# A selective-scan kernel: the stages ahead of each scan in one block, three state buffers, and ScalarE's scan program without its loop

## Chip, cores and metric

The kernel runs on one core of one Trainium2 chip. The metric is device time in microseconds (us). Before the change it is 4311.93 us, the median of three runs (4309.93 to 4312.72).

## What is computed

Two sequences (B = 2) of T = 2048 tokens with C = 256 channels pass through a mixer with a selective scan and then a feed-forward part with gated attention and experts. The change touches the mixer alone. Cut to what matters:

```python
h  = layernorm(x) * (1 + gain) + shift           # adaLN, per token
xn = rmsnorm(h)                                  # per token
xm, z = split(xn @ W_in.T)                       # 512 channels each
u  = silu(conv4(xm) + conv_b)                    # causal, per channel, 4 taps
dt, Bm, Cm = split(u @ W_x.T)                    # 64, 64, 64
delta = softplus(dt @ W_dt.T + b_dt)
for t in tokens:                                 # state: 512 channels x 64
    state = exp(delta_t * A) * state + (delta_t * u_t) * Bm_t
    y_t   = state @ Cm_t
out = ((y + u * Dp) * silu(z)) @ W_out.T + h
x   = x + gate * out
```

## The kernel before, in words

The loop `for b in range(B)` (L486 on) does one sequence after the other. T falls into CH = 4 chunks of BANK = 512 tokens, or NT = 16 tiles of P = 128; the 512 channels are ND = 4 groups `m` of 128; NS = 64 is the number of states. Each engine has its own program in a block; a block ends when all engines are through it, and engines wait for one another by semaphores only. There is no planner: the order of each engine's program is the order of the code.

Ahead of each scan there are four blocks. `norm_stats` takes the statistics of 16 tiles (L250) and their inverse deviations. `modulated_norm` makes `h` on VectorE, two operations of 128x256 a tile (L285, L291), with ScalarE's squares behind it. In `transposed` VectorE scales `h` to `nb` (L356), TensorE turns it (L375), ScalarE keeps it as `xnT`, and GpSimd adds `gate * h` to `resid` in two operations over all 4096 columns (L420, L424). The fourth block has the products `W_in` (L565), the convolution by channel group over all 2048 tokens (L698, L702), silu (L630), the products `W_x` (L574, L580), the turned `B` (L600), and softplus in NV = 8 units of 1024 columns: products `W_dt` (L593), `Abs` and `Exp` on ScalarE, then VectorE's relu out of PSUM (L710), four factors of a polynomial (L717), the sum (L722), GpSimd's `delta * u` (L731), turning (L609) and keeping (L654).

The scan is one block of 512 steps k for both sequences together, 256 each: chunk `c`, state `n`. In a step ScalarE scales two tiles of `duT` and two identities by `B` (L832, `dBT` and `dg`), makes four decays `dA` (L840), and saves the last column of step k - 2 (L846, `hlast`); TensorE puts `dBu` into two PSUM buffers (L786, L788), each of which waits until the scans of the step before have read it, and adds the turned `hc` of an earlier step to `yT` (L796); VectorE scans four channel groups (L918); GpSimd multiplies the state by `C` (L898, `hc`); SyncE fetches `cbc`, two states at a time. `dBT`, `dg`, `dA`, `hst`, `hc` and `cbc` have two buffers each. The first scan of step k waits so:

```python
dve.wait_ge(s_last, k + 1 - 2 + FREE_LAST)
dve.wait_ge(s_hc, k + 1 - 2 + FREE_HC)
```

so GpSimd must be through with step k - 2. ScalarE's program has a loop over pairs of states in each chunk (`act.Fori(4, NS - 3, 2)`), with the state's number in a register (`ds(n, 1)`); TensorE's has one too; VectorE's and GpSimd's are written out.

Of the kernel before, what the change touches and what calls it, by code (L numbers as in the profile page):

```python
# [44 lines left out]
def adaln_mamba_moe(nc, t, out, dbg=None):  # L45
# [21 lines left out]
    with ExitStack() as whole:  # L67
# [37 lines left out]
        rw = sb(whole, "rw", [P, 2, NTA * NE])  # L105
# [121 lines left out]
        def norm_stats(tag, src, lo, hi, load=False, fetch=None):  # L227

            with ExitStack() as ph:
                std = sb(ph, tag + "_std", [P, NTA])
                diff = sb(ph, tag + "_diff", [P, NTA])
                s_st, s_mv, s_ve, s_sd, s_rs = (sem(f"{tag}_{n}") for n in ("st", "mv", "ve", "sd", "rs"))
                n = hi - lo
                block = ph.enter_context(nc.Block())

                if fetch:
                    @block.sync  # L240
                    def _(sp):
                        fetch(sp)

                @block.vector
                def _(dve):
                    if load:
                        dve.wait_ge(x_loaded[lo // NT], 16 * (NT // GR))
                    with dve.Fori(lo, hi - GR + 1, GR) as i:
                        for p in range(GR):
                            nc.vector.bn_stats(tile(st, i + p, 6), tile(src, i + p)).then_inc(s_st, 1)  # L250
                    dve.wait_ge(s_st, n)

                    _, mean0, cv0, _, mean1, cv1 = (st[:].rearrange("p (t s) -> p s t", s=6)[:, v, lo:hi]
                                                    for v in range(6))
                    nc.vector.tensor_tensor(diff[:, lo:hi], mean0, mean1, ALU.subtract).then_inc(s_mv, 1)
                    nc.vector.tensor_tensor(mean[:, lo:hi], mean0, mean1, ALU.add).then_inc(s_mv, 1)
                    nc.vector.tensor_tensor(std[:, lo:hi], cv0, cv1, ALU.add).then_inc(s_mv, 1)
                    dve.wait_ge(s_mv, 3)
                    nc.vector.scalar_tensor_tensor(out=diff[:, lo:hi], in0=diff[:, lo:hi], scalar=0.25,
                                                   in1=diff[:, lo:hi], op0=ALU.mult, op1=ALU.mult).then_inc(s_mv, 1)  # L260
                    nc.vector.tensor_scalar_mul(mean[:, lo:hi], mean[:, lo:hi], 0.5).then_inc(s_mv, 1)
                    nc.vector.tensor_scalar(std[:, lo:hi], std[:, lo:hi], 1.0 / C, EPS_LN,
                                            ALU.mult, ALU.add).then_inc(s_mv, 1)
                    dve.wait_ge(s_mv, 6)
                    nc.vector.tensor_tensor(std[:, lo:hi], std[:, lo:hi], diff[:, lo:hi], ALU.add).then_inc(s_ve, 1)
                    dve.wait_ge(s_sd, 1)
                    nc.vector.reciprocal(rstd[:, lo:hi], std[:, lo:hi]).then_inc(s_rs, 1)

                @block.scalar
                def _(act):  # L270
                    act.wait_ge(s_ve, 1)
                    nc.scalar.activation(std[:, lo:hi], std[:, lo:hi], ACT.Sqrt).then_inc(s_sd, 1)

        def modulated_norm(tag, src, dst, lo, dst_lo, b, shift, gain, ssq_too):

            with ExitStack() as ph:
                junk = [sb(ph, f"{tag}_junk{p}", [P, C]) for p in range(2)]
                s_c, s_h, s_q = (sem(f"{tag}_{n}") for n in ("centred", "h", "sq"))
                block = ph.enter_context(nc.Block())

                @block.vector
                def _(dve):
                    with dve.Fori(0, NT - GR + 1, GR) as i:
                        for p in range(GR):
                            nc.vector.scalar_tensor_tensor(out=tile(dst, i + p + dst_lo), in0=tile(src, i + p + lo),  # L285
                                                           scalar=mean[:, ds(i + p + lo, 1)], in1=mod[:, b, gain, :],
                                                           op0=ALU.subtract, op1=ALU.mult).then_inc(s_c, 1)
                        for p in range(GR):
                            if p == 0:
                                dve.wait_ge(s_c, i + GR)  # L290
                            nc.vector.scalar_tensor_tensor(out=tile(dst, i + p + dst_lo), in0=tile(dst, i + p + dst_lo),  # L291
                                                           scalar=rstd[:, ds(i + p + lo, 1)], in1=mod[:, b, shift, :],
                                                           op0=ALU.mult, op1=ALU.add).then_inc(s_h, 1)

                if ssq_too:
                    @block.scalar
                    def _(act):
# [8 lines left out]
        def transposed(tag, n, lo, src, src_lo, dstT, dst_cols, w, b, mode, gate, psl=None):  # L306

            with ExitStack() as ph:
# [1502 lines left out]
```

## Time and profile before

| | |
|---|---|
| median of three runs | 4311.93 us |
| time of the profiled execution | 4310.86 us |
| its span | 4309.1 us |
| VectorE busy | 3464.8 us, 80% |
| scans (L918) | 2048 of 128x512, 2430.6 us busy |
| stages ahead of the first scan | 34.1 to 226.9 us |
| first scan's block, first to last start | 226.9 to 1462.4 us |
| stages ahead of the second scan | 1557.4 to 1749.4 us |
| attention and experts | from about 3082 us |

Read it by stage: the two scans' blocks hold 57% of the span, the two stages ahead of them 9%. "Idle before" is the time for which an engine had nothing to run ahead of an instruction, with the engine that released it.

### The profile page before, as it was taken

To read this page: it belongs to the slowest core of one execution; us is meant where nothing else is said; L and a number is where in the kernel's file an instruction comes from. 1 tells how busy PE (TensorE), PEld (TensorE's weight loads), DVE (VectorE), ACT (ScalarE), POOL (GpSimd) and SP (SyncE) were. 2 spreads that over 40 slices of the span, in tenths; PEclk is the share of its full clock that TensorE was granted. 3 is DMA by queue.
4 is the path that set the end of the run, shared out by engine and by line. 5 is a ranking of instruction groups with operands and counts; after the bars stand their busy time and mean duration, and the time that the engine had idled before them with its cause. 6 is when DMAs were issued, how large, how long until landed. Compare 5 with 4: busy or idle time off the path is not lost. (4 is left out here: it accounts for less than half of the span.)

```text
span 4309.1 us, 79495 instructions
## 1 busy us (share of the span) xinstructions
PE 3859.3 (90%) x25872; PEld 3186.1 (74%) x25872; DVE 3464.8 (80%) x4221; ACT 2831.7 (66%) x5697; POOL 2467.3 (57%) x650
## 2 busy tenths in 40 slices
PE   4689999999999857799999999998699988989999
PEld 2289999999999733799999999997455555446666
DVE  6789999999999657899999999997477544664443
ACT  2689999999999526899999999996111123123332
POOL 1189999999999621799999999997000000000000
PEclk7799999999999977899999999999799999999999
DMA  2021222222222201222222222222200000010000
GB/s 76 34 54 54 54 54 54 56 56 55 54 54 54 69 20 44 44 54 56 56 54 54 54 54 54 56 56 65 54 1 1 1 11 1 0 39 10 10 11 10
DMA packets 103896, 176.98 MB, mean 41 GB/s; under 512 B 9297, under 2 KB 31441, under 8 KB 102737
## 3 DMA queue, kind: packets, MB, share of 16 engines
q1 hardware_dynamic: 103760, 175.44, 16.1%
q8 instruction: 53, 0.87, 0.1%
q14 instruction: 83, 0.67, 0.1%
HBM read 161.78 MB, written 13.63 MB: 41 GB/s over the span
## 5 line engine op out<-in xcount | busy, mean ns | idle before, releaser
L918 DVE TENSOR_TENSOR_SCAN hst<-dA,hlast,dBu 128x512 f32<-128x512 f32 x2048 | 2430.6, 1259 | 53.4 <-POOL hc L898 29.6
L898 POOL TENSOR_TENSOR hc<-hst,cbc 128x2048 f32<-128x2048 f32 x512 | 2334.9, 4561 | 166.1 <-DVE hst L918 145.6
L840 ACT ACTIVATE dA<-xd,a_neg 128x512 f32<-128x512 f32 x2048 | 1304.9, 708 | 0.0
L788 PE MATMUL dBu<-dg,duT 128*128 128x128 f32 x8192 | 1251.1, 275 | 0.0
L788 PEld LDWEIGHTS dBu<-dg,duT 128*128 128x128 f32 x8192 | 1077.7, 192 | 0.0
L796 PE MATMUL yT<-ident,hc 128*128 128x128 f32 x8192 | 980.5, 273 | 8.1 <-POOL hc L898 8.1
L796 PEld LDWEIGHTS yT<-ident,hc 128*128 128x128 f32 x8192 | 913.4, 141 | 9.1 <-POOL hc L898 9.1
L786 PE MATMUL dBu<-ident,dBT 128*128 128x128 f32 x4096 | 811.7, 280 | 120.2 <-DVE hst L918 97.8
L832 ACT ACTIVATE dBT<-duT,bT 128x512 f32<-128x512 f32 x1024 | 684.2, 716 | 170.2 <-PE dBu L788 165.7
L786 PEld LDWEIGHTS dBu<-ident,dBT 128*128 128x128 f32 x4096 | 489.8, 141 | 218.4 <-DVE hst L918 205.6
L1118 PE MATMUL psq<-wq,n1T 128*128 128x384 f32 x1024 | 348.4, 491 | 6.4 <-DVE q_acc L1273 5.6
L832 ACT ACTIVATE dg<-ident,bT 128x128 f32<-128x128 f32 x1024 | 347.6, 387 | 0.0
L1752 DVE SCALAR_TENSOR_TENSOR hs<-psm,rw,hs 128x256 f32<-128x256 f32 x256 | 112.0, 479 | 242.2 <-PE psm L1623 242.2
L1785 POOL TENSOR_TENSOR resid<-resid,hs 128x1024 f32<-128x1024 f32 x8 | 18.8, 2351 | 461.9 <-DVE hs L1773 461.9
L1118 PEld LDWEIGHTS psq<-wq,n1T 128*128 128x128 f32 x1024 | 188.8, 191 | 126.4 <-DVE q_acc L1273 10.7
L1612 PE MATMUL psg<-n2T,w 128*128 128x512 f32 x512 | 233.2, 599 | 1.4 <-DMA w<-in_w 1.4
L1623 PEld LDWEIGHTS psm<-w,inter 128*128 128x128 f32 x1024 | 194.6, 190 | 53.3 <-issue 30.1
L1623 PE MATMUL psm<-w,inter 128*128 128x256 f32 x1024 | 231.3, 379 | 0.0
L1362 POOL MEMSET cmask<- 128x128 f32 x1 | 0.2, 205 | 401.4 <-POOLq L1044 401.4
L1273 DVE SCALAR_TENSOR_TENSOR q_acc<-psq,rw,q_acc 128x384 f32<-128x384 f32 x224 | 138.3, 617 | 106.5 <-PE psq L1118 99.6
L731 POOL TENSOR_TENSOR u<-u,xd 128x1024 f32<-128x1024 f32 x16 | 37.6, 2348 | 249.8 <-DVE xd L722 249.8
L1612 PEld LDWEIGHTS psg<-n2T,w 128*128 128x128 f32 x512 | 95.4, 192 | 96.7 <-issue 93.8
(217 smaller groups left out, 2764.5 us busy)
## 6 DMA issues: line engine op xcount, KB each, us to landing
cbc<-c_dram SPq DMA_DIRECT2D x256, 512.0 KB, 4.9
u_dram<-u SPq DMA_DIRECT2D x8, 1024.0 KB, 3.9
ur<-u_dram SPq DMA_DIRECT2D x8, 1024.0 KB, 6.6
resid<-in_x SPq DMA_DIRECT2D x8, 512.0 KB, 7.5
w<-in_w SPq DMA_DIRECT2D x4, 1024.0 KB, 10.2
out<-resid SPq DMA_DIRECT2D x8, 512.0 KB, 2.9
wq<-in_qkv SPq DMA_DIRECT2D x6, 512.0 KB, 7.5
wmod<-in_wmod SPq DMA_DIRECT2D x1, 1536.0 KB, 6.7
```

Source lines behind the costliest of these rows:

```text
L786: last = nc.tensor.transpose(dst, dBT[q][:, i, cols], ident[:])
L788: last = nc.tensor.matmul(dst, duT[:, c * TPC + i, cols], dg[q][:, i - NC, :], start=True, stop=True)
L796: last = nc.tensor.matmul(yT[:, i, m * P:(m + 1) * P], hc[q][:, m, i * P:(i + 1) * P], ident[:], is_transpose=True, start=first and m == 0 ...
L832: last = nc.scalar.activation(dst, src, ACT.Copy, scale=bT[:, c * TPC + i, ds(n, 1)])
L840: nc.scalar.activation(dA[q][:, m, :], xd[:, m, c * BANK:(c + 1) * BANK], ACT.Exp, scale=a_neg[:, m, ds(n, 1)]).then_inc(s_dA, 1)
L898: nc.gpsimd.tensor_tensor(hc[w][:], hst[w][:], cbc[r][:, w, :].unsqueeze(1) .to_broadcast([P, ND, BANK]), ALU.mult).then_inc(s_hc, 1)
L918: nc.vector.tensor_tensor_scan(hst[q][:, m, :], dA[q][:, m, :], dBu[f][:, j, :], hlast[:, m, n:n + 1], ALU.mult, ALU.add).then_inc(s_scan, 1)
L1118: last = nc.tensor.matmul(psq[:, e % RING, 0:QKV], n1T[:, k, i * P:(i + 1) * P], wq[:, k, e, :], start=(k == 0), stop=(k == KC - 1))
L1273: nc.vector.scalar_tensor_tensor(out=acc[p][:], in0=psq[:, e % RING, 0:QKV], scalar=w_e, in1=acc[p][:], op0=ALU.mult, op1=ALU.add).then_in ...
L1612: last = nc.tensor.matmul(psg[at % UNITS][:], w1[:, k, e, m * P:(m + 1) * P], n2T[:, k, c * BANK:(c + 1) * BANK], start=(k == 0), stop=(k ...
L1623: last = nc.tensor.matmul(psm[:, e % 2, i, :], inter[e % 2][:, m, i * P:(i + 1) * P], w2[:, m, e, :], start=(m == 0), stop=(m == KI - 1))
L1752: nc.vector.scalar_tensor_tensor(out=tile(hs, at), in0=psm[:, e % 2, i, :], scalar=rw[:, 1, at * NE + e:at * NE + e + 1], in1=tile(hs, at) ...
```

## The change

It makes four edits, all in the mixer.

1. The four blocks ahead of a scan become one. Statistics go by halves, all that follows by chunks of 512 tokens: `modulate(c)`, `rms_scale(c)`, `turn_normed(c)`, `in_products(c)`, `convolve(c)` (16 operations of 128x512 in place of 4 of 128x2048), `silu(c)`, `x_products(c)`. `h` no longer has a buffer of its own: it goes through the three `square` buffers, `nb` lies in `ex[0]`, GpSimd's product in `poly`. The gate is eight GpSimd operations of 128x1024. A softplus unit is a pair of channel groups of one chunk, no longer half the tokens of one group; its relu and `Abs` are two operations of 512. The output `u` and `C` are stored chunk by chunk.
2. `hst` has three buffers (`HR = 3`).
3. ScalarE's scan program is written out, without loop and registers.
4. `rw` (the experts' and attention's gate weights) is made only behind the mixer.

The words that came with the change also say that two products over `h` are left out. In the code VectorE has 48 operations of 128x256 a sequence as before (32 for `h`, 16 for `nb`), and GpSimd the same two products and sums, by chunks.

```diff
@@ stages ahead of a scan: TensorE, ScalarE, VectorE, GpSimd
+                        turn_normed(0)
+                        pe.wait_ge(s_w, 16 * 3)
+                        for c in range(CH):
+                            in_products(c)
+                            if c + 1 < CH:
+                                turn_normed(c + 1)
+                        x_products(0)
+                        x_products(1)
+                        turn_b(0)
+                        delta_products(0)
+                        delta_products(1)
+                        x_products(2)
+                        turn_b(1)
+                        x_products(3)
...
+                        keep_in(0)
+                        for c in range(1, CH):
+                            keep_normed(c)
+                            keep_in(c)
+                        silu(0)
+                        silu(1)
+                        keep_x(0)
+                        silu(2)
...
+                        def modulate(c):
+                            if c >= HR:
+                                dve.wait_ge(s_gt, c - HR + 1)
+                                dve.wait_ge(s_sqn, (c - HR + 1) * TPC)
+                                dve.wait_ge(s_nb, (c - HR + 1) * TPC)
...
+                        def rms_scale(c):
+                            cols = slice(lo + c * TPC, lo + (c + 1) * TPC)
+                            dve.wait_ge(s_rt, c + 1)
+                            then(nc.vector.reciprocal(rnorm[:, cols], rnorm[:, cols]))
+                            for p in range(TPC):
+                                i = c * TPC + p
+                                if c:
+                                    dve.wait_ge(s_tr, i - TPC + 1)
...
+                        rms_scale(2)
+                        rms_scale(3)
                         dve.wait_ge(s_zero, 1)
...
+                        for c in range(CH):
+                            convolve(c)
+
+                        dve.wait_ge(s_gt, CH)
...
+                            for j in range(2):
+                                dve.wait_ge(s_ab, 2 * v + j + 1)
+                                nc.vector.tensor_scalar(xd[:, m0 + j, chunk(c)], x[:, j, :],
...
@@ scan
+                    HR = 3
-                    hst = [sb(ph, f"hst{b}_{q}", [P, ND, BANK]) for q in range(2)]
+                    hst = [sb(ph, f"hst{b}_{q}", [P, ND, BANK]) for q in range(HR)]
...
-                            with act.Fori(4, NS - 3, 2) as n:
-                                for q in range(2):
-                                    decay(c, n + q, q)
-                                    save_last(c * NS + n + (q - 2), n + (q - 2), q)
-                                    scale_b(c, n + (q + 1), 1 - q)
...
+                        scale_b(0)
+                        for k in range(CH * NS):
+                            decay(k)
+                            if k >= 2:
+                                save_last(k - 2)
+                            if k + 1 < CH * NS:
+                                scale_b(k + 1)
+                            if k % NS == 2 and k > NS:
+                                keep_y(k // NS - 1)
...
-                                    dve.wait_ge(s_last, k + 1 - 2 + FREE_LAST)
-                                    dve.wait_ge(s_hc, k + 1 - 2 + FREE_HC)
+                                    dve.wait_ge(s_last, k + 1 - HR + FREE_LAST)
+                                    dve.wait_ge(s_hc, k + 1 - HR + FREE_HC)
```

How the instructions move, at three places. First VectorE ahead of a scan, from the scaling of `h` to the first softplus unit. Before:

```order
L692 UNCONDITIONAL_BRANCH
L694 MEMSET xd 128x4x3
L698 TENSOR_SCALAR u<-xd,chan 128x2048
L702 SCALAR_TENSOR_TENSOR u<-xd,chan,u 128x2048 x3
L698 TENSOR_SCALAR u<-xd,chan 128x2048
L702 SCALAR_TENSOR_TENSOR u<-xd,chan,u 128x2048 x3
L698 TENSOR_SCALAR u<-xd,chan 128x2048
L702 SCALAR_TENSOR_TENSOR u<-xd,chan,u 128x2048 x3
L698 TENSOR_SCALAR u<-xd,chan 128x2048
L702 SCALAR_TENSOR_TENSOR u<-xd,chan,u 128x2048 x3
L710 TENSOR_SCALAR xd<-psx,chan 128x1024
```

With the change (`square_*` holds `h`, `ex_0` holds `nb`):

```order
L615 SCALAR_TENSOR_TENSOR square_0<-resid,mean,mod 128x256 x4
L621 SCALAR_TENSOR_TENSOR square_0<-square_0,rstd,mod 128x256 x4
L635 RECIPROCAL rnorm<-rnorm 128x4
L640 SCALAR_TENSOR_TENSOR ex_0<-square_1,rnorm,norm_w 128x256 x4
L629 TENSOR_SCALAR rnorm<-ssq 128x4 x2
L635 RECIPROCAL rnorm<-rnorm 128x4
L640 SCALAR_TENSOR_TENSOR ex_0<-square_2,rnorm,norm_w 128x256 x4
L635 RECIPROCAL rnorm<-rnorm 128x4
L640 SCALAR_TENSOR_TENSOR ex_0<-square_0,rnorm,norm_w 128x256 x4
L651 TENSOR_SCALAR u<-xd,chan 128x512 x4
L655 SCALAR_TENSOR_TENSOR u<-xd,chan,u 128x512 x12
```

The scaling of chunk 1 now stands ahead of chunks 2 and 3, and each convolution group works on 512 columns instead of 2048.

Second GpSimd in the same stages. Before:

```order
L420 TENSOR_TENSOR t_gsrc<-h,mod 128x4096
L424 TENSOR_TENSOR resid<-resid,t_gsrc 128x4096
L313 UNCONDITIONAL_BRANCH
L724 UNCONDITIONAL_BRANCH
L731 TENSOR_TENSOR u<-u,xd 128x1024 x8
```

With the change:

```order
L710 TENSOR_TENSOR poly<-square_0,mod 128x1024
L715 TENSOR_TENSOR resid<-resid,poly 128x1024
L710 TENSOR_TENSOR poly<-square_1,mod 128x1024
L715 TENSOR_TENSOR resid<-resid,poly 128x1024
L710 TENSOR_TENSOR poly<-square_2,mod 128x1024
L715 TENSOR_TENSOR resid<-resid,poly 128x1024
L710 TENSOR_TENSOR poly<-square_0,mod 128x1024
L715 TENSOR_TENSOR resid<-resid,poly 128x1024
L720 TENSOR_TENSOR u<-u,xd 128x2x512 x8
```

The two operations over 4096 columns have become eight over 1024, which can begin as soon as the first chunk of `h` is there.

Third ScalarE in the scan, one step and a part of the next. Before, in the loop:

```order
L840 ACTIVATE dA_1<-xd,a_neg 128x512
L845 ISA
L846 REGISTER_ALU
L846 ACTIVATE hlast<-hst_1 128x4
L829 ISA
L832 ISA
L832 ACTIVATE dBT_0<-duT,bT 128x512
L832 ISA
L832 ACTIVATE dBT_0<-duT,bT 128x512
L832 ISA
L832 ACTIVATE dg_0<-ident,bT 128x128
L832 ISA
L832 ACTIVATE dg_0<-ident,bT 128x128
```

With the change:

```order
L831 ACTIVATE dA_0<-xd,a_neg 128x512 x4
L838 ACTIVATE hlast<-hst_1 128x4
L823 ACTIVATE dBT_1<-duT,bT 128x512 x2
L823 ACTIVATE dg_1<-ident,bT 128x128 x2
L831 ACTIVATE dA_1<-xd,a_neg 128x512 x4
L838 ACTIVATE hlast<-hst_2 128x4
L823 ACTIVATE dBT_0<-duT,bT 128x512 x2
L823 ACTIVATE dg_0<-ident,bT 128x128 x2
L831 ACTIVATE dA_0<-xd,a_neg 128x512 x4
```

The register and loop instructions are gone, and `hlast` is read from three state buffers in turn; the work and its order are the same.

## Rows read from the trace of the kernel before

**Rows 1.** The page: busy time of the engines, and share of the span

```profile
PE 3859.3 (90%) x25872; PEld 3186.1 (74%) x25872; DVE 3464.8 (80%) x4221; ACT 2831.7 (66%) x5697; POOL 2467.3 (57%) x650
```

**Rows 2.** Windows: busy us (x instructions) of PE, PEld, DVE, ACT, POOL; PEclk, DMA share, GB/s

```profile
34.00:82.00 48.00, 6.57 (x32) 5.39 (x32) 42.98 (x74) 13.20 (x50) 17.61 (x2) 0.52 0.07 22
...
400.00:1400.00 1000.00, 957.37 (x8281) 918.11 (x8281) 983.55 (x829) 930.77 (x1876) 943.99 (x208) 1.00 0.22 54
```

**Rows 3.** The page: costliest groups of the scan, and the wait ahead of them

```profile
L918 DVE TENSOR_TENSOR_SCAN hst<-dA,hlast,dBu 128x512 f32<-128x512 f32 x2048 | 2430.6, 1259 | 53.4 <-POOL hc L898 29.6
L898 POOL TENSOR_TENSOR hc<-hst,cbc 128x2048 f32<-128x2048 f32 x512 | 2334.9, 4561 | 166.1 <-DVE hst L918 145.6
L832 ACT ACTIVATE dBT<-duT,bT 128x512 f32<-128x512 f32 x1024 | 684.2, 716 | 170.2 <-PE dBu L788 165.7
L786 PEld LDWEIGHTS dBu<-ident,dBT 128*128 128x128 f32 x4096 | 489.8, 141 | 218.4 <-DVE hst L918 205.6
```

**Rows 4.** VectorE in time order, scan steps (start us, length us, first)

```profile
236.53 9.49 DVE L918 TENSOR_TENSOR_SCAN hst<-dA,hlast,dBu 128x512 f32<-128x512 f32 x8 [0.16 <-POOL hc L898]
246.19 9.48 DVE L918 TENSOR_TENSOR_SCAN hst<-dA,hlast,dBu 128x512 f32<-128x512 f32 x8 [0.17 <-ACT dA L840]
```

**Rows 5.** GpSimd in time order, the same steps

```profile
241.49 9.23 POOL L898 TENSOR_TENSOR hc<-hst,cbc 128x2048 f32<-128x2048 f32 x2 [0.40 <-DVE hst L918]
```

**Rows 6.** ScalarE in time order, one step of the scan

```profile
808.29 1.34 ACT L832 ACTIVATE dBT<-duT,bT 128x512 f32<-128x512 f32 x2 [0.21 <-PE dBu L788]
...
812.57 0.19 ACT L846 ACTIVATE hlast<-hst 128x4 f32 x1
```

**Rows 7.** VectorE in time order, the stages ahead of the first scan

```profile
34.14 5.33 DVE L250 BATCH_NORM_STATS2 st<-resid  x16 [0.86 <-PEq L109]
41.62 1.67 DVE L285 SCALAR_TENSOR_TENSOR h<-resid,mean,mod 128x256 f32 x4 [0.62 <-PEq L232]
...
57.18 8.80 DVE L333 TENSOR_SCALAR rnorm<-ssq 128x16 f32<-128x16 f32 x1 [1.17 <-PEq L276]
...
66.87 14.38 DVE L356 SCALAR_TENSOR_TENSOR t_nb<-h,rnorm,norm_w 128x256 f32<-128x256 f32 x16 [0.35 <-DVE rnorm L336]
...
90.42 1.29 DVE L698 TENSOR_SCALAR u<-xd,chan 128x2048 f32<-128x2048 f32 x1 [7.75 <-ACT xd L636]
91.74 7.13 DVE L702 SCALAR_TENSOR_TENSOR u<-xd,chan,u 128x2048 f32<-128x2048 f32 x3
...
143.32 1.28 DVE L710 TENSOR_SCALAR xd<-psx,chan 128x1024 f32<-128x1024 f32 x1 [19.38 <-ACT ex L666]
...
155.37 2.46 DVE L717 SCALAR_TENSOR_TENSOR poly<-square,ex 128x1024 f32<-128x1024 f32 x1
...
226.89 9.48 DVE L918 TENSOR_TENSOR_SCAN hst<-dA,hlast,dBu 128x512 f32<-128x512 f32 x8 [4.56 <-PE dBu L788]
```

**Rows 8.** GpSimd in time order, the same stages

```profile
57.15 8.80 POOL L420 TENSOR_TENSOR t_gsrc<-h,mod 128x4096 f32<-128x4096 f32 x1 [55.66 <-SPq L313]
154.41 2.35 POOL L731 TENSOR_TENSOR u<-u,xd 128x1024 f32<-128x1024 f32 x1 [79.57 <-DVE xd L722]
```

**Rows 9.** VectorE in time order, 128x512 operations behind the scan

```profile
1505.32 2.71 DVE L1005 SCALAR_TENSOR_TENSOR ur<-ur,chan,psy 128x512 f32<-128x512 f32 x4
1507.95 2.49 DVE L1013 TENSOR_TENSOR yg<-zs,ur 128x512 f32<-128x512 f32 x4
```

**Rows 10.** TensorE in time order, products at either clock

```profile
82.56 27.70 PE L565 MATMUL psx<-xnT,win 128*128 128x512 f32 x64 [0.83 <-PEq L313]
...
164.29 3.78 PE L593 MATMUL psx<-dtb,wdt 64*128 64x512 f32 x4 [5.51 <-ACT duT L654]
```

**Rows 11.** Busy time and TensorE's clock around its change

```profile
75.00:80.00 5.00, 4.83 (x23) 4.43 (x24) 4.97 (x14) 3.59 (x10) 0.00 (x0) 0.50 0.00 0
84.00:88.00 4.00, 4.00 (x11) 1.83 (x10) 0.00 (x0) 1.21 (x3) 0.00 (x0) 1.00 0.00 0
```

**Rows 12.** ScalarE in time order, the table load ahead of the first silu

```profile
97.19 1.28 ACT L630 ACT_TABLE_LOAD   x1
```

More of the change, by code:

```diff
@@ L225, in tile @@
             return buf[:, ds(i * width, width)]
[L227 to L297, printed above, removed]
-                        act.sem_inc(s_q, 2)
-                        with act.Fori(0, NT - 1, 2) as i:
-                            for p in range(2):
-                                act.wait_ge(s_h, i + p + 1)
-                                act.wait_ge(s_q, i + p + 1)
-                                nc.scalar.activation(junk[p][:], tile(dst, i + p + dst_lo), ACT.Square,
-                                                     accum_out=ssq[:, ds(i + lo + p, 1)]).then_inc(s_q, 1)
@@ L556, in _ @@
+                        for c in range(CH):
+                            sp.wait_ge(s_us[c], 16)
+                            sp.wait_ge(s_cs[c], 16)
                     @block.tensor
                     def _(pe):
[L558 to L568 removed]
@@ new lines, in in_products @@
+                        def in_products(c):
+                            pe.wait_ge(s_cp, (c + 1) * TPC)
+                            for m in range(ND):
+                                at = c * ND + m
+                                if at >= 2:
+                                    pe.wait_ge(s_xm, at - 1)
+                                for k in range(KC):
+                                    last = nc.tensor.matmul(ps_i[:, at % 2, :], win[:, k, m * P:(m + 1) * P],
+                                                            xnT[:, k, chunk(c)], start=(k == 0), stop=(k == KC - 1))
+                                last.then_inc(s_mm, 1)
@@ L693, in _ @@
                     def _(dve):
[L694 to L704 removed]
+                        step = [0]
@@ new lines, in then, with stats @@
+                        def then(ins):
+                            step[0] += 1
+                            ins.then_inc(s_v, 1)
+                            dve.wait_ge(s_v, step[0])
+                        def stats(g):
+                            first, end = lo + g * HT, lo + (g + 1) * HT
+                            for i in range(first, end):
+                                nc.vector.bn_stats(tile(st, i, 6), tile(resid, i)).then_inc(s_bn, 1)
+                            dve.wait_ge(s_bn, end - lo)
+                            variance(then, std, diff, first, end)
+                            nc.vector.tensor_tensor(std[:, first:end], std[:, first:end], diff[:, first:end],
+                                                    ALU.add).then_inc(s_ve, 1)
@@ new lines, in convolve @@
+                        def convolve(c):
+                            for k in range(TAPS):
+                                for m in range(ND):
+                                    at = (c * TAPS + k) * ND + m
+                                    src = xd[:, m, c * BANK + k:(c + 1) * BANK + k]
+                                    if k == 0:
+                                        dve.wait_ge(s_xm, c * ND + m + 1)
+                                        nc.vector.tensor_scalar(u[:, m, chunk(c)], src, chan[:, m, 0:1], None,
+                                                                ALU.mult).then_inc(s_cv, 1)
+                                    else:
+                                        dve.wait_ge(s_cv, at - ND + 1)
+                                        nc.vector.scalar_tensor_tensor(out=u[:, m, chunk(c)], in0=src,
+                                                                       scalar=chan[:, m, k:k + 1], in1=u[:, m, chunk(c)],
+                                                                       op0=ALU.mult, op1=ALU.add).then_inc(s_cv, 1)
```

520 lines of the change are left out of this document (243 added, 277 removed).

## The prediction

> **What bounds the kernel now.** I read the page's busy times first: VectorE is busy for 80% and TensorE for 90% of the span, but GpSimd only for 57% [rows 1], so the stages differ, and the windows say how. From 400 to 1400 us, inside the first scan, VectorE is busy for 98.4%, GpSimd for 94.4%, ScalarE for 93.1% and TensorE for 95.7%, with its clock at the upper level throughout [rows 2]. The window holds 829 scans, four to a step: 4.825 us a step, and 512 steps make 2470 us, 57% of the span. In that stretch VectorE bounds, with three engines close behind.
>
> What it waits for is small and regular. Ahead of all scans it stood idle for 53.4 us, mostly put down to GpSimd's `hc` [rows 3]. In time order, eight scans (two steps) run on end for 9.49 us, then comes a gap of 0.16 to 0.17 us [rows 4]. One of these gaps is put down to `dA`; since it has the same size and rhythm, I take it for the same wait, of several semaphores that come nearly together. Within a group, scans start (9.49 - 1.26) / 7 = 1.176 us apart, 4.70 us a step; from group to group it is 246.19 - 236.53 = 9.66 us, 4.83 us a step [rows 4]. The 0.26 us lost in two steps is more than the gap, as a scan's end overlaps the next one's start where nothing separates them.
>
> GpSimd shows why. It runs two `hc` in 9.23 us with 0.40 us of waiting for the scans ahead of the pair [rows 5]. With two state buffers, a step's scans can't begin before the `hc` of two steps earlier has ended; that `hc` starts after its own scans have ended, takes 4.56 us [rows 3], and with a handover at either end this comes to 4.83 + 0.13 us where the scans between would take 4.70. So each waits for the other in turn. GpSimd itself could go on: a second `hc` starts 9.23 - 4.56 = 4.67 us behind the first.
>
> The stages ahead of a scan take 226.89 - 34.14 = 192.8 us [rows 7], and as much for the second sequence.
>
> **The change, part by part.**
>
> *Third state buffer.* A step now waits for the `hc` of three steps earlier. That is over by about 4.9 us after its scans, and the buffer is wanted 9.4 us after them: the wait has 4.5 us to spare. What is late next? GpSimd's shortest pitch of 4.67 us is 0.03 below VectorE's 4.70, so it keeps up, just. ScalarE goes from the start of `dBT` to the end of `hlast` in 812.57 + 0.19 - 808.29 = 4.47 us [rows 6] and waits 170.2 us in 512 steps, 0.33 a step, for TensorE; TensorE's weight loads wait 218.4 us ahead of L786, 0.43 a step, nearly all for the scans [rows 3]. Taken from 4.83, these leave floors of 4.50 and 4.40 us. None is above 4.70. The gain is (4.825 - 4.70) x 512 = 64 us; I take 60, since at each chunk's third step ScalarE also copies `yT`, and what slack hides there may now show. Bounds: 64 us, and 28 us if a step stops at 4.77, halfway, because GpSimd pays its wake-up each time.
>
> *ScalarE's program written out.* Register and loop instructions go; the activations are the same. They lie beside other work: ScalarE's idle time is a wait for TensorE [rows 6]. I cost the edit at nothing. More code has to be loaded; VectorE's and GpSimd's scan programs are written out already, and their idle time there is almost all waits for each other [rows 3], so I bound a cost at 0 to 10 us. Moving `rw` costs nothing: an address.
>
> *Stages ahead of the scan*, per sequence:
>
> 1. Statistics: the 16 tiles as before, 5.33 us [rows 7]; two chains of seven small operations, each waiting for the last, in place of one (+1.8 us). From 34.1 us, `h` begins at about 42.9 instead of 41.6.
> 2. `h`, gate and `nb`. VectorE has 48 operations of 128x256; four take 1.67 us [rows 7], 0.40 from start to start, 19.2 us in all. GpSimd has eight of 128x1024 at 2.35 us [rows 8], 18.8 us. Do they overlap? Before, a VectorE operation on 16 numbers a partition took 8.80 us beside GpSimd's 8.80, and the 16 `nb` took 14.38 us where 6.5 are due [rows 7, 8]; an L717 took 2.46 us for 1024 columns, where 1.3 are due, with `u * delta` at work from 154.41 on. So these operations wait for GpSimd's and the two add up: 38.0 us, to about 81, with 2 to 3 us of round trips for the roots and turned tiles: 84 us.
> 3. Products `W_in` (64 instructions in 27.70 us [rows 10], 6.9 a chunk) for chunks 0 and 1 now run under item 2; before they began behind it, and the convolution started at 90.42. But TensorE comes from idleness and its first products would be at 1.2 GHz: in the trace it worked through 75 to 80 us at 0.50 and had 1.00 from 84 on [rows 11]. That adds some 3 us. Convolution from about 87.
> 4. Convolution: 16 single-input operations, at about 0.37 us (1.29 for 2048 columns), and 48 of 128x512 at (2.49 - 0.69) / 3 = 0.60 us [rows 9], together 35 us against 33.5 before (four groups of 91.74 + 7.13 - 90.42 = 8.4 [rows 7]). It ends at 122 instead of 124.
> 5. Then the products `W_x`. TensorE is through with `W_in` at about 104; table load (1.28 us [rows 12]) and silu of chunk 0 (four of 512 columns, about 0.55 us each) take 3.5 us; four chunks of `W_x` at 8 x 0.86 = 6.9 us, two delta products (3.4), turned `B` and copies (2.5) give 141 us for the first relu, against 143.3.
> 6. Eight softplus units as before, but with relu in two halves out of PSUM at (2.71 - 0.75) / 3 = 0.65 us [rows 9], 1.30 against 1.19: +0.9 us.
>
> Together about -2 us a sequence, -4 in all. Bounds for both: -28 us if GpSimd's operations disappeared behind VectorE's, and the slow clock of the last rival.
>
> On item 2 the Trainium skill has a rule that speaks against chopping up the gate: "SBUF — State Buffer", section "Who interferes with whom", says that VectorE and GpSimd share one port pair as an exclusive lock, held for the whole instruction by whoever starts first, when the VectorE instruction has two SBUF inputs or a two-port mode. By that rule nothing of the 18.8 us is hidden, and the trace agrees (14.38 us); a sum without it would be the 4220 us of the second rival. The scan escapes it, since `dBu` lies in PSUM, and the trace agrees: eight scans took 9.48 us at the scan's start, where half of them have no `hc` beside them, and 9.49 later [rows 4, 7].
>
> **The sum.** The profiled execution took 4310.86 us, 1.1 below the median of 4311.93. 4310.9 - 60 - 4 = 4247; against the median 4248. I give 4248 us.
>
> **The rivals.**
>
> *Another engine takes the bound at once.* For it: three are above 93% busy, and GpSimd's pitch is 0.03 us from VectorE's. Against it: their waits [rows 3]. At 4.77 us a step the gain is 28 us: 4312 - 28 - 4 = 4280 us. It decides when GpSimd's own cycle exceeds 4.70 us.
>
> *The stages get much shorter.* If GpSimd's gate hides (-12 us a sequence) and no product is at the lower clock (-3), with the scan as forecast: 4220 us. The 14.38 us row speaks against it.
>
> *Slower than before: TensorE stays at 1.2 GHz ahead of the scan.* By chunks, products come in bursts of 6.9 us with waits between, for `xnT`, for silu. At the upper clock 64 instructions take 27.7 us, 0.43 each; at the lower four took 3.78, about 0.86 each [rows 10]. `W_in` and `W_x` have 128: 55 us a sequence, most of it ahead of the first relu. 4248 + 110 = 4358 us. It decides once waits between bursts are long enough for the clock to fall; half of it still gives 4303. Against it: from chunk 1 on the gaps come to only 2 or 3 us.
>
> *The change does not drop the two products that its words name.* It doesn't; they are priced in item 2 as kept, and this changes no number.
>
> **How the numbers follow.** Forecast 0.77; another engine 0.12; shorter stages 0.06; slow clock 0.05, of which 0.03 ends above 4320. About 0.2%, 9 us, is what a measurement of this kernel tells from no change. Faster: 0.94; same: 0.02; slower: 0.04. The range reaches from 4230, with 64 us in the scan and 18 in the stages, to 4278, the unfavourable end of the forecast (50 us in the scan, 16 us lost in the stages), just short of the second case.
>
> **What would show each step.** Right: scans 1.176 us apart across steps, about 4.71 us a step, and less than 15 us of idle time ahead of them; GpSimd's idle time ahead of `hc` at 0.05 us a step; a first relu near 141 us; first scan near 225 us; `nb` and `h` operations stretched wherever a gate operation runs. Wrong: a step of 4.77 or more with ScalarE or TensorE never waiting; long issue gaps on ScalarE; PEclk at 0.5 between 85 and 140 us.

## The result, and the profile after

The changed kernel takes **4293.34 us** (median of 6 runs, 4291.53 to 4295.63); the kernel before, run beside it, 4311.89 (6 runs). The ratio is 0.9958, 95% interval 0.9946 to 0.9969: faster by 0.4%. The forecast was 4248, with a range that began at 4230 and ended at 4278; the measured time lies 15 us above its end. The direction was right; of the 64 us forecast, 18.6 came. The profiled execution took 4293.42 us.

The page of the changed kernel. These are its groups of the scan, to be read against [rows 3] (busy us, mean ns of one | idle before it, what ended it):

```profile
L889 DVE TENSOR_TENSOR_SCAN hst<-dA,hlast,dBu 128x512 f32<-128x512 f32 x2048 | 2431.9, 1260 | 13.0 <-PE dBu L778 9.1
L869 POOL TENSOR_TENSOR hc<-hst,cbc 128x2048 f32<-128x2048 f32 x512 | 2333.5, 4558 | 128.4 <-DVE hst L889 125.1
...
L776 PEld LDWEIGHTS dBu<-ident,dBT 128*128 128x128 f32 x4096 | 490.2, 141 | 177.0 <-DVE hst L889 166.2
```

VectorE's idle time ahead of the scans fell from 53.4 us to 13.0, and none of it is put down to `hc` any more. The 9.1 us put down to `dBu` are only the two waits ahead of the first scan of each sequence, 4.57 us each, which the kernel before had too; inside the scans 3.9 us are left, and the profile names nobody for them. GpSimd still waits for the scans (125.1 of its 128.4 us), so it is early. TensorE's weight loads show 166.2 us of waiting for the scans, 0.32 a step, and yet TensorE is late. The time order says how. The changed kernel's TensorE, two steps in the first scan (start us, length us, first):

```profile
806.34 0.44 PE L776 MATMUL dBu<-ident,dBT 128*128 128x128 f32 x2 [0.20 <-DVE hst L889]
...
807.73 1.91 PE L786 MATMUL yT<-ident,hc 128*128 128x128 f32 x16
809.47 0.38 PE L776 MATMUL dBu<-ident,dBT 128*128 128x128 f32 x2
...
811.03 0.44 PE L776 MATMUL dBu<-ident,dBT 128*128 128x128 f32 x2
...
812.41 1.91 PE L786 MATMUL yT<-ident,hc 128*128 128x128 f32 x16
...
815.85 0.44 PE L776 MATMUL dBu<-ident,dBT 128*128 128x128 f32 x2 [0.20 <-DVE hst L889]
```

Each half of `dBu` (two channel groups) lies once in PSUM, so its next contents can be written only when the scans that read it are over. TensorE does three things in a fixed order: the second half of the next step's `dBu` (from 806.34, released by a step's last scan), 16 blocks of `yT` (807.73 to 809.47, without a wait here), the first half for the step after (809.47 to about 811.0). From 806.34 to the next start it is 811.03 - 806.34 = 4.69 us, and 0.20 us went by ahead of that. The scans between take 4.69, so in every second step VectorE's first scan comes some 0.11 us late for want of that first half. The trace's steps start 4.80 and 4.71 us apart in turn, 4.757 in the mean of the first sequence, against 4.71 and 4.94, mean 4.831, before. That this lateness is TensorE's, the rows alone only suggest; e4 tests it. The scan of one sequence went from 1235.5 to 1216.5 us and that of the other from 1236.9 to 1216.7: **39 us** where the forecast had 60.

The rest was lost ahead of the scans. VectorE of the changed kernel in the stages, to be read against [rows 7] (there is no row of the gap; "us" runs over all operations of a row):

```profile
42.28 1.67 DVE L615 SCALAR_TENSOR_TENSOR square<-resid,mean,mod 128x256 f32<-128x256 f32 x4
...
51.08 7.89 DVE L615 SCALAR_TENSOR_TENSOR square<-resid,mean,mod 128x256 f32<-128x256 f32 x4
...
60.68 5.85 DVE L640 SCALAR_TENSOR_TENSOR ex<-square,rnorm,norm_w 128x256 f32<-128x256 f32 x4
...
91.74 0.88 DVE L640 SCALAR_TENSOR_TENSOR ex<-square,rnorm,norm_w 128x256 f32<-128x256 f32 x2 [7.20 <-PE ps_t L374]
92.91 0.88 DVE L640 SCALAR_TENSOR_TENSOR ex<-square,rnorm,norm_w 128x256 f32<-128x256 f32 x2 [0.29 <-PE ps_t L374]
93.71 1.67 DVE L651 TENSOR_SCALAR u<-xd,chan 128x512 f32<-128x512 f32 x4
...
123.90 8.03 DVE L655 SCALAR_TENSOR_TENSOR u<-xd,chan,u 128x512 f32<-128x512 f32 x12
151.81 1.41 DVE L688 TENSOR_SCALAR xd<-ps_x,chan 128x512 f32<-128x512 f32 x2 [19.88 <-ACT ex L565]
...
235.45 1.28 DVE L889 TENSOR_TENSOR_SCAN hst<-dA,hlast,dBu 128x512 f32<-128x512 f32 x1 [4.57 <-PE dBu L778]
```

GpSimd's gates beside them:

```profile
45.63 5.29 POOL L710 TENSOR_TENSOR poly<-square,mod 128x1024 f32<-128x1024 f32 x1 [44.14 <-DVE square L621]
50.99 2.34 POOL L715 TENSOR_TENSOR resid<-resid,poly 128x1024 f32<-128x1024 f32 x1
53.48 2.34 POOL L710 TENSOR_TENSOR poly<-square,mod 128x1024 f32<-128x1024 f32 x1
55.89 2.40 POOL L715 TENSOR_TENSOR resid<-resid,poly 128x1024 f32<-128x1024 f32 x1
```

TensorE from its first turned tile to the products `W_x`:

```profile
65.79 0.69 PE L374 MATMUL ps_t<-ident,ex 128*128 128x128 f32 x2 [1.79 <-DVE ex L640]
71.53 1.08 PE L374 MATMUL ps_t<-ident,ex 128*128 128x128 f32 x4 [5.05 <-ACT xnT L489]
73.18 8.89 PE L385 MATMUL ps_i<-xnT,win 128*128 128x512 f32 x16 [0.57 <-ACT xnT L489]
...
83.12 0.69 PE L374 MATMUL ps_t<-ident,ex 128*128 128x128 f32 x4 [0.61 <-ACT xnT L489]
84.28 7.13 PE L385 MATMUL ps_i<-xnT,win 128*128 128x512 f32 x16 [0.47 <-ACT xnT L489]
...
102.97 7.13 PE L385 MATMUL ps_i<-xnT,win 128*128 128x512 f32 x16 [0.47 <-ACT xnT L489]
114.67 5.21 PE L394 MATMUL ps_d<-u,wx 128*128 128x512 f32 x8 [4.56 <-ACT u L503]
119.81 3.65 PE L400 MATMUL ps_d<-u,wx 128*64 128x512 f32 x8
123.38 3.70 PE L394 MATMUL ps_d<-u,wx 128*128 128x512 f32 x8
```

The same engine's granted clock (the number behind POOL's busy time) in three of these stretches:

```profile
70.00:75.00 5.00, 2.90 (x6) 1.55 (x7) 4.96 (x3) 2.34 (x8) 4.75 (x2) 0.50 0.01 2
...
110.00:114.00 4.00, 0.11 (x1) 0.00 (x0) 4.00 (x9) 3.83 (x6) 0.00 (x0) 1.00 0.00 0
114.00:118.00 4.00, 3.33 (x5) 1.52 (x6) 4.00 (x8) 3.07 (x6) 0.00 (x0) 0.57 0.51 197
```

What to see: the first relu comes at 151.81 us, and from there to the first scan it takes 83.6 us, as before (226.89 - 143.32). So all that the stages lost was lost ahead of the relu, and there TensorE is the chain: `W_in` from 73.18 to 110.10, a gap of 4.56 for table load and silu, then `W_x` without a pause. `W_in` began 9.4 us sooner than in [rows 10], but what follows until the relu now takes 78.6 us where it took 60.8. Half of that is `W_in` itself, 36.9 us instead of 27.7: three pauses of 2.2 us between chunks, and 1.8 us of slow clock. So it ended when it ended before (110.10 against 110.26), and from there to the relu it took 41.7 us instead of 33.1. The stages grew from 192.7 to 201.5 us and, for the second sequence, from 191.9 to 203.0: **20 us lost**, where the forecast had 4 gained. 39 gained, 20 lost and 2 lost behind the last scan make up the 17.4 us between the two profiled executions (4310.86 and 4293.42), to 0.3 us.

### The profile page after: what moved, and what is told of

It is laid out like the page before. It is cut to its first block and busy times, and to the rows that moved or that the text cites. A ratio compares the mean times of both kernels' runs of the same rounds, so it can differ in the third digit from the quotient of the medians.

```text
span 4291.6 us, 71739 instructions
## 1 busy us (share of the span) xinstructions
PE 3871.7 (90%) x25872; PEld 3187.6 (74%) x25872; DVE 3481.1 (81%) x4361; ACT 2842.7 (66%) x5749; POOL 2474.4 (58%) x662
## 5 line engine op out<-in xcount | busy, mean ns | idle before, releaser
L869 POOL TENSOR_TENSOR hc<-hst,cbc 128x2048 f32<-128x2048 f32 x512 | 2333.5, 4558 | 128.4 <-DVE hst L889 125.1
L776 PEld LDWEIGHTS dBu<-ident,dBT 128*128 128x128 f32 x4096 | 490.2, 141 | 177.0 <-DVE hst L889 166.2
L1595 PEld LDWEIGHTS psm<-w,inter 128*128 128x128 f32 x1024 | 194.6, 190 | 53.3 <-issue 30.1
```

The costliest lines, as they stand in the source:

```text
L776: last = nc.tensor.transpose(dst, dBT[q][:, i, cols], ident[:])
L869: nc.gpsimd.tensor_tensor(hc[w][:], hst[k % HR][:], cbc[r][:, w, :].unsqueeze(1) .to_broadcast([P, ND, BANK]), ALU.mult).then_inc(s_hc, 1)
L1595: last = nc.tensor.matmul(psm[:, e % 2, i, :], inter[e % 2][:, m, i * P:(i + 1) * P], w2[:, m, e, :], start=(m == 0), stop=(m == KI - 1))
```

## The experiments

All were timed beside the kernel before, whose medians in the three sets were 4312.39 (e1 to e4), 4310.72 (e5 to e8) and 4311.65 us (e9 to e11). "Step" is the mean time from step to step in the first sequence's scan; "stages" runs from the first statistics operation to the first scan, for either sequence. Both are read from the profiled execution.

| run | median us | ratio to before, 95% | step us | stages us |
|---|---|---|---|---|
| the change | 4293.34 | 0.9946 to 0.9969 | 4.757 | 201.5, 203.0 |
| e1_scan_alone | 4271.64 | 0.9892 to 0.9922 | 4.758 | 192.7, 191.8 |
| e2_loop_out_alone | 4309.55 | 0.9986 to 1.0004 | 4.829 | 192.9, 192.0 |
| e3_two_buffers | 4332.85 | 1.0035 to 1.0063 | 4.830 | 203.5, 201.4 |
| e4_split | 4260.15 | 0.9865 to 0.9895 | 4.693 | 203.3, 203.0 |
| e5_scan_split | 4235.95 | 0.9813 to 0.9840 | 4.692 | 192.7, 191.8 |
| e6_less_gpsimd | 4289.68 | 0.9940 to 0.9967 | 4.756 | 201.4, 201.4 |
| e7_stage_order | 4277.55 | 0.9913 to 0.9940 | 4.756 | 194.6, 194.2 |
| e8_no_gate | 4265.79 | 0.9879 to 0.9910 | 4.756 | 190.2, 189.7 |
| e9_gates_late | 4276.20 | 0.9905 to 0.9932 | 4.757 | 193.7, 193.4 |
| e10_all | 4225.57 | 0.9788 to 0.9815 | 4.692 | 184.5, 182.8 |
| e11_split_two | 4313.18 | 0.9995 to 1.0013 | 4.837 | 192.7, 192.2 |

### Which part does what: e1, e2, e3

**e1_scan_alone**: the kernel before, with the whole scan block of the change in place of its own, and `rw` placed beside `hs`.

> The kernel before with the change's scan block alone (third state buffer, ScalarE's scan program written out); the stages ahead of the scan stay as before. If the gain and the loss add: the changed kernel's step is 4.757 us against 4.831, times 512 = -38 us, so about 4274 us, and the first scan starts at 226.9 us. A theory in which the new stages change the scan's pace (other addresses, another clock) would put the step elsewhere than 4.757 us.

**e2_loop_out_alone**: the same with `HR = 2`, so that only ScalarE's program is written out.

```diff
-                    HR = 3
+                    HR = 2
```

> The same, with two state buffers: only ScalarE's loop is gone. Theory (ScalarE waits for TensorE anyway): no change, 4312 us and a step of 4.83 us. Rival (part of the gain came from the loop's register work): up to 20 us faster, step 4.79 us.

**e3_two_buffers**: the changed kernel with that same line.

> The changed kernel with two state buffers in the scan. It shows the new stages alone. Theory: 4293 + 38 = 4331 us, slower than before by 8 to 9 us for each sequence, with the first scan at 235.4 us and a step of 4.83 us.

Measured: the scan block alone gains 41 us (4271.64 against 4312.39) and the stages alone cost 20 us (4332.85 against 4312.39); e1's stages are those of before, to 0.2 us. Written out alone, ScalarE's program changes nothing that can be told from noise (interval 0.9986 to 1.0004). From e2 to e1 the only edit is the third state buffer, and it gives 38 of the 41 us; that leaves no cost of loading more code that can be measured. The two halves of the change don't touch each other: e3's step is the old one, and the two differences add up to the change's gain within 2 us.

### What holds the scan: e4, e5, e6, e11

**e4_split**: the changed kernel; TensorE adds `yT` in two parts, twelve blocks and four, with the first half of the next `dBu` between them. The loop's body becomes:

```diff
-    b_products(c, n + (q + 1), 1 - q)
-    accumulate(k + n + (q - 1), 1 - q)
+    b_half(c, n + (q + 1), 1 - q, 1)
+    acc_part(k + n + (q - 1), 1 - q, 0)
+    b_half(c, n + (q + 2), q, 0)
+    acc_part(k + n + (q - 1), 1 - q, 1)
```

> The changed kernel with TensorE's adding to yT cut in two in each step: 12 of the 16 turned blocks ahead of the first half of dBu for the next step, 4 behind it. The work is the same. Theory A (what is late now is the first half of dBu, which stands behind the second half and all 16 blocks: after the last scan's end 0.17 + 4.24 + 0.43 = 4.84 us where the scans need 4.71): the half comes 0.44 us earlier, every step takes 4.71 us, 4293 - 24 = 4269 us. Theory B (GpSimd's pitch and handover hold the step at 4.757): no change, 4293 us. Theory C (TensorE has no time left, its order does not matter): no change or slower.

**e5_scan_split**: the stages of before with this scan block.

> The stages of before, the change's scan block, and TensorE's adding to yT cut in two. If the three findings add: 4312 - 38 - 24 = 4250 us, with the first scan at 226.9 us and steps of 4.71 us. If the cut is worth nothing: 4274 us.

**e6_less_gpsimd**: the changed kernel; `hc` is formed for three of the four channel groups only, and the fourth group's share of `y` is left out.

> The changed kernel with GpSimd's product over three of the four channel groups (the fourth group's share of y is left out, its buffer set to zero once): hc takes about 3.4 instead of 4.56 us. Theory A (TensorE's order bounds the step): still 4.757 us a step, 4293 us. Theory B (GpSimd bounds the step): 4.71 us a step, 4269 us.

**e11_split_two**: as e5, with `HR = 2`.

> The kernel before with two state buffers, and only TensorE's adding cut 12 to 4 around the first half of the next dBu (ScalarE's loop written out as in the change). Theory (with two buffers VectorE's scan waits for GpSimd's hc to free the buffer, and TensorE's lateness matters only once that wait is gone): step stays 4.83 us, time 4308 to 4313 us. Rival (TensorE's chain is the bound in both cases, and the third buffer itself is worth little): step 4.70 to 4.76 us, time 4240 to 4275 us.

Measured: e4 took 33 us less than the change (4293.34 against 4260.15), and its step fell to 4.693, under the 4.70 that I had taken as VectorE's floor. The idle time ahead of the scans changed little, from 13.0 to 11.4 us, of which 9.1 are once more the two first waits:

```profile
L914 DVE TENSOR_TENSOR_SCAN hst<-dA,hlast,dBu 128x512 f32<-128x512 f32 x2048 | 2400.5, 1264 | 11.4 <-PE dBu L778 11.3
```

TensorE of e4, one step:

```profile
808.81 0.44 PE L776 MATMUL dBu<-ident,dBT 128*128 128x128 f32 x2
...
810.19 1.47 PE L787 MATMUL yT<-ident,hc 128*128 128x128 f32 x12
811.50 0.38 PE L776 MATMUL dBu<-ident,dBT 128*128 128x128 f32 x2
...
812.83 0.60 PE L787 MATMUL yT<-ident,hc 128*128 128x128 f32 x4
813.49 0.44 PE L776 MATMUL dBu<-ident,dBT 128*128 128x128 f32 x2
```

From the start of the second half to the end of the first now takes 812.83 - 808.81 = 4.02 us, not 4.69, and the half is there when VectorE turns to it. With that, nearly all scans start 1.172 us apart, 4 x 1.172 = 4.687, and the step gained more than the 4.71 that I had counted on. In the 4.71 of the undisturbed steps of the change, the second scan starts 1.197 us behind the first and the others 1.172; since e4 has none of this, I put it down to the same lateness, which no run here shows by itself. e5 gives the same step in the old stages; its time of 4235.95 is 14 us under the 4250 expected, since the cut took out 33 us and not 24, and the change's scan block alone 41 and not 38. With e6, GpSimd's `hc` took 3.47 us instead of 4.56, and the step stayed at 4.756:

```profile
L871 POOL TENSOR_TENSOR hc<-hst,cbc 128x1536 f32<-128x1536 f32 x512 | 1774.1, 3465 | 676.5 <-DVE hst L891 676.5
```

GpSimd, three hundredths from the bound by my count, was not the bound. And e11 shows the order of the two waits: with two state buffers, cutting TensorE's adding changes nothing (4313.18 us, 0.2 above the theory's range, and a step of 4.837). TensorE's chain lay hidden behind the wait for `hc`, and the third buffer uncovered it.

### What the stages lost: e7 to e10

**e7_stage_order**: the changed kernel; ScalarE copies the first turned chunk ahead of the last squares, and takes the first chunk's silu ahead of the last chunk of `xd`.

```diff
                         rms_root(1)
-                        squares(3)
                         keep_normed(0)
+                        squares(3)
...
                             keep_normed(c)
+                            if c == CH - 1:
+                                silu(0)
                             keep_in(c)
-                        silu(0)
```

> The changed kernel with two moves in ScalarE's program ahead of the scan: xnT of chunk 0 is kept before the squares of chunk 3, and silu of chunk 0 stands before the last four copies of the products W_in. Theory (from the start of W_in TensorE is the path, so what counts is when it starts, 73.2 us now, and the 4.6 us gap ahead of W_x): W_in starts at about 68 us, the gap goes, first scan at about 226 us, 2 x 9 = 18 us faster, 4275 us. Rival (VectorE's convolution is the path, from 93.7 to 131.9 us): the first relu moves by less than 2 us and the time stays at 4293 us.

**e8_no_gate**: the changed kernel; GpSimd's gate of `h` and its addition to `resid` are left out.

> The changed kernel without GpSimd's gate ahead of the scan (gate times h is left out of resid). Theory (VectorE's operations with two SBUF inputs and GpSimd's exclude one another): the seven gate operations that run before the products W_in disappear, W_in starts about 12 to 14 us earlier, at 60 us, and so does the scan: 4293 - 26 = 4267 us. Rival (the gate is hidden): 4293 us.

**e9_gates_late**: all the work, but three of the four gates wait for the convolution's end.

```diff
                             if c:
                                 pool.wait_ge(s_gt, c)
+                                pool.wait_ge(s_cv, CH * TAPS * ND)
```

> The changed kernel, and GpSimd's gates of chunks 1 to 3 start only when VectorE has ended the convolution; chunk 0's stays where it is. All the work is done. Theory (the gates, beside VectorE's h and nb operations, keep both engines waiting for one another, and nothing before the first relu needs them): the stages shrink nearly as they did with no gates at all (from 201.5 and 203 us to about 191 to 193 us), since the three gates (14 us at 2.35 us an operation) fit into the 20 us that VectorE waits ahead of its first relu; step of the scan 4.757 us as before it; time 4273 us (4267 to 4280). Rival (what the kernel without gates saved was the gates' own work, which has to be done somewhere ahead of the first relu): the first relu waits for the last gate, stages 197 to 203 us, time 4283 to 4294 us.

**e10_all**: e4, e7 and e9 together, and `convolve(0)` ahead of `rms_scale(3)` on VectorE.

> The changed kernel with all that was found: late gates of chunks 1 to 3, ScalarE keeps the first turned chunk ahead of the last squares and takes the first chunk's silu ahead of the last chunk of xd, VectorE convolves chunk 0 ahead of the last nb, and TensorE's adding in the scan is cut 12 to 4 around the first half of the next dBu. Theory (the stages in chunks lose by order, not by their kind, and the two halves of the change add up): W_in begins at about 62 us, the first relu comes at 133 to 138 us, stages 184 to 189 us, under the 192.3 us of the kernel before; step 4.69 us; time 4231 us (4222 to 4240), so faster than the old stages with the same scan (4235.95). Rival (W_in and W_x one after another on TensorE take 70 us and more from whatever start, with a slow clock in each burst, so little is left to win): first relu at 141 us as without gates, stages 189 to 192 us, time 4236 to 4244 us.

Measured: the order on ScalarE alone gave back 7 and 9 us, nearly all by the second of its two moves. TensorE of e7:

```profile
67.66 5.40 PE L385 MATMUL ps_i<-xnT,win 128*128 128x512 f32 x8 [0.56 <-ACT xnT L489]
75.61 3.70 PE L385 MATMUL ps_i<-xnT,win 128*128 128x512 f32 x8 [2.54 <-ACT xd L497]
...
108.10 3.60 PE L394 MATMUL ps_d<-u,wx 128*128 128x512 f32 x8
```

Counted from the start of the stages (32.68 us here, 33.93 in the change), `W_in` began 4.3 us sooner, but then waited 2.54 us for ScalarE's copies of its results. The second chunk's products came 1.5 us sooner, and `W_in`'s end only 0.6. ScalarE was itself waiting then, 4.64 us, for a sum that stands behind the second chunk's `nb` in VectorE's program. The silu moved ahead did the rest: the gap of 4.56 us ahead of `W_x` is gone, and its first eight products take 3.60 us instead of 5.21. So the theory, that what counts is when `W_in` starts, did not hold here. Without gates the stages fell by 11 and 13 us, more than the two orders of ScalarE; VectorE of that kernel runs everywhere at the rate that in the changed kernel only stretches without a gate had:

```profile
49.52 1.67 DVE L615 SCALAR_TENSOR_TENSOR square<-resid,mean,mod 128x256 f32<-128x256 f32 x4
...
52.90 1.67 DVE L640 SCALAR_TENSOR_TENSOR ex<-square,rnorm,norm_w 128x256 f32<-128x256 f32 x4
...
141.06 1.41 DVE L688 TENSOR_SCALAR xd<-ps_x,chan 128x512 f32<-128x512 f32 x2 [21.41 <-ACT ex L565]
```

e9 has the gates again and keeps most of that: 193.7 and 193.4 us, first relu at 143.11. Its GpSimd does six of the eight gate operations in 14.6 us, where VectorE waits 20 us for TensorE anyway:

```profile
44.72 5.28 POOL L711 TENSOR_TENSOR poly<-square,mod 128x1024 f32<-128x1024 f32 x1 [43.23 <-DVE square L621]
50.08 2.34 POOL L716 TENSOR_TENSOR resid<-resid,poly 128x1024 f32<-128x1024 f32 x1
123.22 2.36 POOL L711 TENSOR_TENSOR poly<-square,mod 128x1024 f32<-128x1024 f32 x1 [70.80 <-DVE u L655]
```

So the gates cost mostly by where they stand, not by their length. e9's time of 4276.2 lies in the theory's range, its stages half a microsecond outside: the one early gate still stretches what VectorE does beside it, and ScalarE's old order still holds up `W_in`. e10 takes both, and moves one convolution besides, a move that was not run by itself: its `W_in` starts at 59.89 us, the gap ahead of `W_x` is gone, and the relu comes at 134 us:

```profile
59.89 9.92 PE L385 MATMUL ps_i<-xnT,win 128*128 128x512 f32 x16 [0.56 <-ACT xnT L489]
...
98.61 3.60 PE L394 MATMUL ps_d<-u,wx 128*128 128x512 f32 x8
```

It takes **4225.57 us, 2.0% less than the kernel before** (0.9801, interval 0.9788 to 0.9815) and 10 us less than e5, which has the old stages. As the change has them, the chunked stages are the worse form; with their order mended they are 8 and 9 us shorter than the old ones (184.5 and 182.8 against 192.7 and 191.8).

That chunks are the better form is not shown by this, since the old stages with late gates were not run. [rows 7] speaks for a large gain there: two pieces of VectorE's work stand ahead of `W_in` and beside GpSimd's gate, an operation of 8.80 us (the one of the same kind on a quarter of the numbers takes 0.16 us in the change where no gate is beside it) and `nb`, 14.38 us where 6.5 are due. Without the gate beside them that is some 16 us less for each sequence, my estimate from these rows, and more than chunks gained in e10.

The shorter stages of e10 sum up to 39.0 us less than e4, and the medians give 34.6. The profiled executions lie 36.6 us apart: 1.3 us went between the first sequence's scan and the second's stages, 1.1 behind the last scan, and the other 2.0 lie between these executions and the medians. The stretch behind the last scan varied from 1320.8 to 1326.1 us between kernels that are alike there; why is left open.

## Why the prediction was off, step by step

The forecast missed by 45 us at two steps: 21 us in the scan, where TensorE's floor was wrong, and 24 us in the stages, where `W_in` was taken to run under VectorE's and GpSimd's work and the pieces behind it were sized too small.

**Third state buffer.** Right that `hc` would no longer be waited for, that GpSimd would keep up (e6), and in the question "what is late next". Wrong in its answer. The floor of TensorE, 4.40 us, was the step less its idle time. That holds for an engine that can shift its work freely, not for one in a circle: a scan frees a half of `dBu`, TensorE fills it behind 16 blocks of `yT`, the next scan wants it. The circle is 0.20 + 4.69 us plus a handover, against 4.69 us of scans, whatever TensorE's idle share. It made 4.757, near the price of my rival (4.77, 28 us) though its cause was not any engine's load, and 39 us instead of 60 (the term was off by 21 us; e4 took out 33). I had read TensorE's idle shares, never its time order in a step. The sign that I had set for being right, less than 15 us of idle time ahead of the scans, came true (13.0) and said nothing: e4, 33 us faster, has 11.4.

**ScalarE's program written out.** Nothing that can be measured, as forecast (e2).

**Stages.** Items 1 and 6 held (`h` at 42.28 against 42.9; 83.6 us from relu to scan, nothing added for the 0.9 forecast). Item 2 held in kind and in size: GpSimd was through with its gates at 74.8 and VectorE with `nb` of the second chunk at 75.9; eight more `nb`, 3.5 us, then waited for TensorE. Item 3 failed: I let `W_in` of two chunks run under item 2, through by about 87, and it began at 73.18 and was through with the second chunk at 91.41. The sum of item 2 said when both engines would be done, not when the first chunk would be. What held it up were the gates beside the first `h` and `nb`: with three of them moved (e9), `W_in` began 8.4 us sooner, counted from the start of the stages, and 7.8 of these reached the scan. TensorE also waited 5.05 us for `xnT`, because ScalarE's program has the fourth chunk's squares ahead of that copy and these wait for the last `h`. Taking out this wait alone brought the second chunk's products 1.5 us forward and `W_in`'s end 0.6 (e7); with the gates out of the way, the second chunk's products began 3.6 us sooner (e10 against e9). A wait stood in one engine's fixed order, and I had read only the other engine's. The slow clock added 1.8 us (8.89 against 7.13), less than my 3. Item 4 was 38.2 us instead of 35 (an operation with two inputs took 0.66 us, not 0.60), and began at 93.7 instead of 87 since the last `nb`, ahead of it in VectorE's program, waited for TensorE; neither sets the end, since `W_x` of the last chunk starts 8 us after its silu could have been done. Item 5 began at 110.1 instead of 104 (turned tiles and copies put 2.2 us between chunks, for which my sum had nothing), and took 41.7 us instead of 37: the gap 4.56 instead of 3.5, `W_x` 7.2 us a chunk instead of 6.9, 1.5 us of slow clock once more (5.21 against 3.70), and the delta products and copies between the chunks. So the relu came 10.8 us late and the scan 10.5, against my 225. In the second sequence the slow clock took 5.2 us (10.17 for the first chunk of `W_in`, 5.85 for the first eight `W_x`) instead of 3.3, and two sequences lost 20 us instead of gaining 4. My items themselves add up to a gain of 1.4 us a sequence (2.3 by item 5, less 0.9 by item 6), which I wrote as 2.

Item 2's exclusion is shown by e8 and e9, and the rule of the Trainium skill ("SBUF — State Buffer", section "Who interferes with whom") that VectorE and GpSimd hold their shared port as a lock for a whole instruction agrees with both. What I left out is who is held up, and for how long. The first gate took 5.29 us instead of 2.34, while eight short VectorE operations ran on beside it; then a group of four `h` operations took 7.89 us instead of 1.67 while three gate operations ran one behind the other, and each of the first three `h` operations took 2.5 to 2.6 us instead of 0.48. The two engines' sum was right; which of them goes first decides when TensorE can start, and the sum doesn't say that.

**The rivals.** "Another engine takes the bound" came nearest in size, with the wrong engine. "Stages much shorter" fell as built; e10 has a part of it by another way, with the gates moved (8 and 9 us less than the old stages, where the rival had 15). The slow clock cost 1.8 + 1.5 = 3.3 us of `W_in` and `W_x` in the first sequence and 5.2 in the second, not 55 each.

## What to carry to other kernels

An engine's step less its idle time is a floor only if nothing that it makes is wanted in a fixed turn. Before a wait is taken away, write down for each single-buffered tile the circle from its release to its refill, with everything that its producer does in between in program order; where the circle is longer than the consumer's work that lies between (here 4.89 us against 4.69), move the independent work (here four of 16 blocks of `yT`) behind the refill.

When stages are cut in chunks, follow the first chunk through every engine's program: each operation of a later chunk that stands ahead of it can take back a part of the gain (here 7 and 9 us on ScalarE). Then check by a run which of these waits counts, as taking out one may only uncover the next. And work that excludes another engine belongs where that engine waits for a third.

## What the runs showed of the hardware

- Scans with nothing to wait for start 1.172 us apart, with a `hc` of GpSimd beside them nearly all the time (4.687 us for four in e4), though each is listed with 1.26 us. So a late scan costs more than its idle time, at least the overlap of 0.09 us: from the change to e4 the scans of both sequences got 33 us shorter (2433.2 to 2400.2 us), and the idle time ahead of them only 1.6 us.
- TensorE's granted clock fell to the lower level behind a gap of 4.56 us (0.57 in 114 to 118 us; the first eight `W_x` took 5.21 us instead of 3.70, in e8 behind the same gap 6.74), and stayed at the upper one behind gaps of 0.5 to 0.6 us (1.00 from 80 to 114 us, 7.13 us for each later chunk of `W_in`) and behind one of 2.54 us in e7 (3.70 us for eight).
- A 128x1024 gate operation of GpSimd took 5.29 us where VectorE was at work on SBUF and 2.34 to 2.41 us where VectorE itself was held back or idle. The first gate was held back through eight VectorE operations on end; behind it VectorE got one operation in behind each gate operation.
